# A three-stage transformer kernel: the one-off setup of its weights, in another order

**Profiler page.** How to read it: one execution, slowest core, us unless ns; L and a number is a source line. 1 busy time by engine, 2 the same in 40 slices (tenths; PEclk the granted TensorE clock), 3 DMA queues, 4 the chain that set the end, 5 groups by cost and what they waited for, 6 DMA issues and landing times.

```text
span 823.2 us, 18887 instructions
## 1 busy us (share of the span) xinstructions
PE 673.1 (82%) x7618; PEld 472.2 (57%) x7634; DVE 564.5 (69%) x1215; ACT 434.3 (53%) x1230; POOL 212.0 (26%) x399
## 2 busy tenths in 40 slices
PE   0849758898789888998799868988799788966894
PEld 0536444766467655766467645766476656743552
DVE  0596638666875689567966779567956696656755
ACT  0103716484575737483647547482748365754722
POOL 0307224202540153112520254014410353003300
PEclk9969978999999999999999999999999999998997
DMA  8400560036201451056103621155104700353000
GB/s 324 169 1 3 175 239 22 1 130 226 81 18 54 158 207 35 2 168 249 34 2 113 222 85 35 34 172 213 34 2 154 259 14 2 90 204 129 6 1 14
DMA packets 42395, 83.98 MB, mean 102 GB/s; under 512 B 3003, under 2 KB 6596, under 8 KB 41668
## 3 DMA queue, kind: packets, MB, share of 16 engines
q1 hardware_dynamic: 41268, 79.29, 28.0%
q10 hardware_dynamic: 1040, 3.49, 1.1%
HBM read 46.98 MB, written 35.79 MB: 101 GB/s over the span
## 4 chain that ended last, share of the span: by engine, by line
PE 41%; DVE 24%; DMA 15%; ACT 11%; issue 6%; POOL 2%; SPq 0%; POOLq 0%; ACTq 0%; DVEq 0%
DMA pg<-turned 9%; PE big L568 7%; PE small L568 7%; PE big L585 7%; DMA turned<-pst 6%; PE small L729 5%; DVE var L1330 5%; DVE an L1374 4%; ACT pst L1001 3%; PE small L714 3%; ACT ot L1089 2%; PE big L662 2%; DVE mx L1295 1%; ACT sqb L1021 1%; PE small L684 1%
## 5 line engine op out<-in xcount | busy, mean ns | idle before, releaser
L1001 ACT ACTIVATE pst<-big,nb 128x256 f32<-128x256 f32 x256 | 117.9, 474 | 32.0 <-DVE nb L1298 32.0
L1295 DVE TENSOR_REDUCE mx<-big 128x4 f32<-128x1024 f32 x64 | 78.3, 1223 | 52.4 <-PE big L585 51.7
L662 PEld LDWEIGHTS big<-pst,pg 64*64 64x64 f32 x4096 | 67.9, 140 | 52.7 <-DVE an L1374 31.7
L662 PE MATMUL big<-pst,pg 64*64 64x64 f32 x4096 | 75.2, 227 | 23.8 <-DVE an L1374 14.3
L1021 ACT ACTIVATE sqb<-big 128x1024 f32<-128x1024 f32 x64 | 65.1, 1019 | 31.1 <-PE big L662 29.6
L1374 DVE TENSOR_TENSOR an<-big,rstd 128x1024 f32<-128x1024 f32 x64 | 78.3, 1224 | 2.2
L1330 DVE TENSOR_REDUCE var<-sqb 128x64 f32<-128x1024 f32 x64 | 77.3, 1210 | 2.2 <-ACT sqb L1021 2.2
L585 PE MATMUL big<-qk_t 64*128 64x256 f32 x512 | 72.6, 402 | 3.8 <-ACT qk_t L984 3.7
L714 PE MATMUL small<-an,v 128*64 128x130 f32 (+1 forms) x768 | 55.5, 285 | 21.2 <-ACT ot L1089 20.5
L684 PE MATMUL small<-w_qkv,xnv 128*128 128x512 f32 x128 | 64.9, 630 | 8.3 <-DVE h L1476 5.6
L568 PE MATMUL small<-xnt,w_qkv 128*128 128x256 f32 x256 | 63.8, 392 | 0.0
(11 more groups left out here) (210 smaller groups left out, 1244.9 us busy)
## 6 DMA issues: line engine op xcount, KB each, us to landing
turned<-pst SPq DMA_DIRECT2D x128, 257.0 KB
pg<-turned SPq DMA_DIRECT2D x16, 2056.0 KB, 11.0
w_qkv<-in_w_qkv SPq DMA_DIRECT2D x1, 3072.0 KB
xt<-in_x_t SPq DMA_DIRECT2D x8, 256.0 KB, 2.9
xr<-in_x_tok SPq DMA_DIRECT2D x8, 256.0 KB, 2.8
out<-h SPq DMA_DIRECT2D x16, 128.0 KB
an<-in_gate_t ACTq DMA_DIRECT2D x1, 1024.0 KB, 7.5
an<-in_up_t ACTq DMA_DIRECT2D x1, 1024.0 KB, 10.2
```

The lines of the kernel that those rows point to most:

```text
L662: last = mm(mix_place(n)[half[0]:half[1], k_hi * 512 + i * 64:k_hi * 512 + (i + 1) * 64], pg[rows, ib, j], w_rows[rows, it, ib, :], start= ...
L1001: last = A(pst[:, g % 2, h % GH, it * T:(it + 1) * T], big[p % 2][:, (j * TT + it) * T:(j * TT + it + 1) * T], ACT.Exp, bias=nb[:, h, it:i ...
L1295: V.reduce_max(mx[:, hs, :], big[p % 2][:, :].rearrange("p (h t l) -> p h t l", h=2, t=TT), AX)\
```

**Old kernel.**

| | before |
|---|---|
| median of 3 runs | 833.09 us (826.8 to 837.37) |
| profiled execution, its own time | 825.0 us |
| its span | 823.2 us |
| mean granted TensorE clock | 0.955 of full speed |
| TensorE matmul busy | 673.1 us (82%) |
| VectorE busy | 564.5 us (69%) |
| ScalarE busy | 434.3 us (53%) |
| GpSimd busy | 212.0 us (26%) |
| chain that ended last, by engine | PE 41%, DVE 24%, DMA 15%, ACT 11%, issue 6%, POOL 2% |

**Computes.**

```python
ew = exp(w_bias * local_mask); ek = exp(k)                      # token mixer
y = sigmoid(q) * (ew @ (ek * v)) / (ew @ ek)
h = layernorm(y @ out_w + out_b + x)
h = concatenate([cls_tok, h], axis=1)                           # the class token is the same for all images
...
q, k, v = split(layernorm(h) @ w_qkv)                           # 16 heads of 64
attn = softmax(q @ k.T * scale)
attn = einsum('bhij,hg->bgij', attn, reattn_w)                  # heads mixed
attn = (attn - mean_g) * rsqrt(var_g + 1e-3) * gamma + beta     # normalized over the heads
h = h + (attn @ v) @ w_out + b_out
...
scale = 1 / clip(mean(abs(w)), 1e-5)                            # each FFN weight, one mean for the whole matrix
wq = clip(round(w * scale), -1, 1) / scale
h = h + ffn(layernorm(h), w_gate, w_up, w_down)
```

**Change tried.** Six things are moved or altered.

- The three sums over the FFN's weights (`weight_sum`) stand in VectorE's program between the steps of image 0's mixer, and the step "mean" follows right after that mixer; the matmul for their totals is ahead of `mixer_turn`.
- The centring of the mixing matrix and the class token's own score stand between the score pairs (after pair 1 and pair 0); the class score's maximum moves behind pair 0 for every image.
- The class token's key row is copied to SBUF by ScalarE, as its query row is, and VectorE reads the copy.
- TensorE's class value products come after the scores, and their product with w_out after the sums of mixer 1; the products of VectorE for them follow the scores as well.
- TensorE waits for u_q, and no longer only for "mean", ahead of the class scores.
- `sel`, `vbt` and the rows beside them lie in `ot` and no longer in `pg`, and the first gather no longer waits for them.

The step lists of the semaphores, which follow the new order, are left out here.

```diff
         an_flat = an[:].rearrange("p t a c b -> p t (a c b)")
         raw = [an_flat[:, t_, a:a + 8 * T].rearrange("p (a m) -> p a m", m=T) for t_, a in ((0, 0), (0, 8 * T), (1, 0))]
-        sel = pg[:, 0, 0:HP * H].rearrange("p (a g) -> p a g", a=HP)
-        vbt = pg[:, 1, 0:HP * (H + 1)].rearrange("p (a g) -> p a g", a=HP)
-        v_gamma = pg[:, 2, 0:HP]
-        last_row, b_out_row = pg[0:1, 3, 0:H + 1], pg[0:1, 4, 0:M]
+        sel = ot[:, 0, 0:HP * H].rearrange("p (a g) -> p a g", a=HP)
+        vbt = ot[:, 1, 0:HP * (H + 1)].rearrange("p (a g) -> p a g", a=HP)
+        v_gamma = ot[:, 2, 0:HP]
+        last_row, b_out_row = ot[0:1, 3, 0:H + 1], ot[0:1, 4, 0:M]
         w_scale = y0[:, 1, 0:3]
         cls_norm, cls_t = hold[:, 1, :], xnv
...
             def gather(b):
-                if is_(b, 0):
-                    sp.wait_ge(setup_pe.sem, setup_pe.at(0, "z"))
-                else:
+                if not is_(b, 0):
                     sp.wait_ge(pe_r.sem, pe_r.at(b - 1, ("r", NMIX - 1)))
                 for s in s_sh[0] + s_sh[1]:
...
                         pe.wait_ge(dve_r.sem, dve_r.at(b - 1, ("a", NMIX - 3)))
+                    else:
+                        pe.wait_ge(setup_dve.sem, setup_dve.at(0, ("uq", 1)))
                     for it in range(TT):
                         for c in range(MC):
...
                         pe.wait_ge(ff["dve"].sem, ff["dve"].at(b - 1, ("o", 0)))
+                    else:
+                        pe.wait_ge(setup_dve.sem, setup_dve.at(0, "z"))
                 elif (tt, hf) == (0, 1):
...
                                   cls_t[:, c, 0:1], start=(c == 0), stop=(c == MC - 1))
                 last.then_inc(setup_pe.sem, 1)
+
+            def setup_class_out():
                 pe.wait_ge(setup_dve.sem, setup_dve.at(0, "vbt"))
                 for p in pairs:
...
             mixer_out(0)
             setup_class_qk()
+            setup_totals()
             mixer_turn(0)
-            setup_class_value()
-            setup_totals()
             scores(0, None, lambda: mixer_kv(1, [0]))
             mixer_kv(1, [1])
+            setup_class_value()
             turn_class(0)
             mixer_q(1)
             mixer_sums(1)
+            setup_class_out()
             mixer_out(1)
             begin_mixing(0)
...
             act.wait_ge(setup_pe.sem, setup_pe.at(0, "q"))
             A(v[:, 0, :], big[0][:, :], ACT.Copy).then_inc(setup_act.sem, 1)
+            act.wait_ge(setup_pe.sem, setup_pe.at(0, "k"))
+            A(v[:, 1, :], big[1][:, :], ACT.Copy).then_inc(setup_act.sem, 1)
             mixer_turned(0)
             scores(0)
...
                     .then_inc(dve_s.sem, 1)
                 V.tensor_copy(sqc[:, 0:T], big[1][0:H, 64:64 + T]).then_inc(dve_s.sem, 1)
-                dve.wait_ge(dve_s.sem, dve_s.at(b, "sq"))
-                V.reduce_max(mq[:, 0:1], sqc[:], AX).then_inc(dve_s.sem, 1)
-                dve.wait_ge(dve_s.sem, dve_s.at(b, "mq"))
-                V.tensor_scalar(nq[:, 0:1], mq[:, 0:1], -SCALE, None, ALU.mult).then_inc(dve_s.sem, 1)
                 if first:
                     first()
+
+                def class_maximum():
+                    dve.wait_ge(dve_s.sem, dve_s.at(b, "sq"))
+                    if is_(b, 0):
+                        dve.wait_ge(setup_dve.sem, setup_dve.at(0, "scc"))
+                    V.reduce_max(mq[:, 0:1], sqc[:], AX).then_inc(dve_s.sem, 1)
+                    dve.wait_ge(dve_s.sem, dve_s.at(b, "mq"))
+                    V.tensor_scalar(nq[:, 0:1], mq[:, 0:1], -SCALE, None, ALU.mult).then_inc(dve_s.sem, 1)
                 def total(p):
...
                     if p in between:
                         between[p]()
+                    if p == 0:
+                        class_maximum()
                 total(HP - 1)
                 finish_group(NGRP - 1)
...
             dve.wait_ge(setup_pe.sem, setup_pe.at(0, "ct"))
             then(V.tensor_copy(cls_t[:, :, 0:P], bank[3][:, 0:MC * P].rearrange("p (c l) -> p c l", c=MC)))
+            def weight_sum(i):
+                if i == 0:
+                    dve.wait_ge(s_w3, 16 * len(SETUP_FFN))
+                then(V.tensor_reduce(w_mean[:, i:i + 1], raw[i], mybir.AxisListType.XY, ALU.add,
+                                     apply_absolute_value=True))
+
+            def centre_weights():
+                then(V.reduce_sum(mix_mean, mix_rep, AX))
+                done("rm")
+                then(V.tensor_scalar(mix_mean, mix_mean, 1.0 / H, None, ALU.mult))
+                done("rms")
+                then(V.tensor_scalar(mix_rep, mix_rep, mix_mean, None, ALU.subtract))
+                done("ctr")
+                then(V.tensor_tensor(w_mix[:].rearrange("p (k g) -> p k g", g=H),
+                                     mix_rep.unsqueeze(1).to_broadcast([P, QH, H]),
+                                     kd.unsqueeze(2).to_broadcast([P, QH, H]), ALU.mult))
+                then(V.reduce_sum(mix16_mean, mix16, AX))
+                done("rm16")
+                then(V.tensor_scalar(mix16_mean, mix16_mean, 1.0 / H, None, ALU.mult))
+                done("rms16")
+                then(V.tensor_scalar(w_mix16[:], mix16, mix16_mean, -0.5, ALU.subtract, ALU.mult))
+
+            weight_sum(0)
             mixer_y(0)
+            weight_sum(1)
             mixer_out(0)
             mixer_first_norm(0)
+            weight_sum(2)
             mixer_stats(0)
             mixer_norm(0)
-
-            then(V.reduce_sum(mix_mean, mix_rep, AX))
-            done("rm")
-            then(V.tensor_scalar(mix_mean, mix_mean, 1.0 / H, None, ALU.mult))
-            done("rms")
-            then(V.tensor_scalar(mix_rep, mix_rep, mix_mean, None, ALU.subtract))
-            done("ctr")
-            then(V.tensor_tensor(w_mix[:].rearrange("p (k g) -> p k g", g=H),
-                                 mix_rep.unsqueeze(1).to_broadcast([P, QH, H]),
-                                 kd.unsqueeze(2).to_broadcast([P, QH, H]), ALU.mult))
-            then(V.reduce_sum(mix16_mean, mix16, AX))
-            done("rm16")
-            then(V.tensor_scalar(mix16_mean, mix16_mean, 1.0 / H, None, ALU.mult))
-            done("rms16")
-            then(V.tensor_scalar(w_mix16[:], mix16, mix16_mean, -0.5, ALU.subtract, ALU.mult))
+            dve.wait_ge(setup_pe.sem, setup_pe.at(0, "tot"))
+            then(V.tensor_scalar(w_mean[:], bank[3][:, M:M + 3], 1.0 / (FI * M), None, ALU.mult))
+            done("mean")
+            then(V.tensor_scalar(w_mean[:], w_mean[:], QEPS, None, ALU.max))
+            done("meanc")
+            then(V.reciprocal(w_scale, w_mean[:]))
             prod = sqb[:, 0, :]
             prod_h = prod.rearrange("p (h d) -> p h d", d=DH)
-            for name, row, off, u in (("uk", v[:, 0, :], INNER, u_k), ("uq", big[1][:, :], 0, u_q)):
+            for name, row, off, u in (("uk", v[:, 0, :], INNER, u_k), ("uq", v[:, 1, :], 0, u_q)):
                 if name == "uk":
                     dve.wait_ge(setup_act.sem, setup_act.at(0, "qc"))
                 else:
-                    dve.wait_ge(setup_pe.sem, setup_pe.at(0, "k"))
+                    dve.wait_ge(setup_act.sem, setup_act.at(0, "kc"))
                 for c in range(MC):
                     if (name, c) != ("uk", 0):
...
                     done((name + "p", c))
                     then(V.reduce_sum(u[:, c, :], prod_h, AX))
-            done(("uq", 1))
-            then(V.tensor_tensor(prod, v[:, 0, :], big[1][:, :], ALU.mult))
-            done("scp")
-            then(V.reduce_sum(s32[:, 0, :], prod_h, AX))
-            done("scr")
-            then(V.tensor_tensor(s32[0:H, 1, :], s32[0:H, 0, :], ident[0:H, 0:H], ALU.mult))
-            done("scd")
-            then(V.reduce_sum(sqc[:, T:T + 1], s32[0:H, 1, :], AX))
-
-            dve.wait_ge(s_w, 16 * len(SETUP_SP))
+            def class_score():
+                done(("uq", 1))
+                then(V.tensor_tensor(prod, v[:, 0, :], v[:, 1, :], ALU.mult))
+                done("scp")
+                then(V.reduce_sum(s32[:, 0, :], prod_h, AX))
+                done("scr")
+                then(V.tensor_tensor(s32[0:H, 1, :], s32[0:H, 0, :], ident[0:H, 0:H], ALU.mult))
+                done("scd")
+                then(V.reduce_sum(sqc[:, T:T + 1], s32[0:H, 1, :], AX))
+
+            scores(0, None, {0: class_score, 1: centre_weights}, lambda: mixer_in(1))
             dve.wait_ge(setup_pe.sem, setup_pe.at(0, "v"))
             then(V.tensor_tensor(v_gamma, bank[3][:, 0:HP], gamma[:], ALU.mult))
             then(V.tensor_tensor(vbt[:, :, H], bank[3][:, 0:HP], beta[:], ALU.mult))
             done("vg")
             then(V.tensor_tensor(vbt[:, :, 0:H], sel, v_gamma.unsqueeze(2).to_broadcast([P, HP, H]), ALU.mult))
-            dve.wait_ge(s_w3, 16 * len(SETUP_FFN))
-            for i in range(3):
-                then(V.tensor_reduce(w_mean[:, i:i + 1], raw[i], mybir.AxisListType.XY, ALU.add,
```

(22 more changed lines are left out.)

**Effect.** Run time went down by 1.3%.

The changed kernel took 819.14 us (median of 4 runs, 817.08 to 825.84) against 830.09 us before, a ratio of 0.9871 with a 95% interval of 0.9827 to 0.9916: 11 us, or 7 to 14 by the interval. A second set of runs on another chip gave 820.14 us against 826.33 us, a ratio of 0.9893 (0.9832 to 0.9954). The page of the changed kernel begins so; its profiled execution took 820.33 us.

The account below looks back on a forecast made before the run. VectorE was taken to set the order at the setup's end, the gather's second half the time behind the scores. 13.3 less 3.3 gives 10 us; with 833.09 in the upper half of a wide spread, 822 us, range 811 to 831.

Parts of the forecast that it names:

- The sums fit into the mixer's pauses: Image 0's mixer on VectorE: weight sums, 2.2 us each, go into pauses such as the 2.73 us one; cost some 0.3 us.
- Class scores from 67.2 to near 54 us: Setup: first query-key product runs during the u_k and u_q products, so class scores start earlier; about 13 us won.
- A net loss of 2.5 to 3 us to the rounding: GpSimd's weight rounding, now from near 44 us, makes VectorE wait in u products (2 us) and pairs 0 and 1.
- The clock, some 0.5 us: TensorE's clock falls while it waits in the setup; some 0.5 us lost.
- Behind the scores everything fits: Class value products (4.9 us) and w_out chain fit into VectorE's gap at the gather, so the gain is kept.
- The move of the class maximum behind the first pair in the later images: Images other than image 0: the maximum only moves behind pair 0; counted as nothing.

**Why the prediction was right, and which terms were off.**

The forecast was 822 us with a range of 811 to 831 and a gain of about 10 us; the kernel took 819.1 us, 11 us less than before. The main cause is the one that was named: the weight sums and the class token's own score on VectorE and the w_out chain on TensorE stood ahead of the first scores without feeding them. With them moved, VectorE read the class scores at 61.0 us instead of 69.2, and the first gather (it brings in the rows from which the heads are mixed) was issued 7.8 us earlier, 8.4 in a second trace. Counted from the mixer's end, that is, from the start of the second normalization in image 0's mixer, the class scores were read 10.9 us sooner and the gather was issued 10.6 us sooner (9.5 in the second trace).

What the forecast did not say is how the parts depend on each other. The sums and the chain ran at the same time, 6.67 us on VectorE beside 6.22 us on TensorE. With the sums alone put back ahead of the scores, the kernel took 830.5 us, no different from before (ratio 0.9996, interval 0.9957 to 1.0034). With the chain alone put back it took 823.0 us (ratio 0.9918, interval 0.9890 to 0.9946). Counted from the mixer's end, either kernel read the class scores 3.4 us sooner than the kernel before, about what the class score and the centring of the mixing matrix free, which stayed moved in both. What the second one won beyond that came from elsewhere: the rounding on GpSimd was over when its class scores were read, at 69.5 us, and from there to the gather it took 35.1 us instead of 38.4. So the gain needs the move of the sums. What the chain's move adds is 2.8 to 3.9 us between the mixer's end and the gather; in the whole times, with their intervals overlapping (0.9918 against 0.9871 and 0.9893 for the full change), it is not shown.

Point by point:

- *The sums fit into the mixer's pauses at a cost of 0.3 us.* Right in size: from the end of the loads to the mixer's end it took 22.65 us before, 22.92 us in the second trace of the change, and 22.60 to 22.66 in three more kernels with the sums in the same places. The first trace had 25.16 us, with two mixer products that took longer. Whether the sums make that more frequent is open: without them in the pauses the output product took 2.41 us in one trace and 3.43 in another, with them 1.99 to 3.78.
- *Class scores from 67.2 to near 54 us, 13 us won.* The size was nearly right: counted from the mixer's end the class scores began 12.7 us sooner. They began at 57.3 us in the first trace (55.6 in the second) mainly because the mixer ended late there; products with two inputs from SBUF beside the rounding, which took up to 1.63 us instead of 1.21, did the rest.
- *A net loss of 2.5 to 3 us to the rounding, which now meets the u products and the first two pairs, where the class score also stands.* This term failed: as a net loss it is near nothing. The rounding does cost that much: with it moved behind the scores, 2.8 us less passed up to the gather. (In the u products it was 1 us and not the 2 estimated, since GpSimd bore most of the waiting, 2.87 us for an instruction of 1.97.) But the kernel before lost as much to it among its pairs: from the class scores to the gather it took 38.4 us, and 35.1 where the rounding was over by then, even with the class score among the pairs. With TensorE's clock kept up, that stretch took 37.1 us after the change, no longer than before.
- *The clock, some 0.5 us.* This term failed: it was about 3 us. TensorE waited 7.9 us for u_q, the granted clock was 0.54 of full speed in the 8.8 us after that, near the lower of its two levels (1.2 GHz of 2.4), and the class scores and first dot products took 5.9 us (1.89, 1.89 and 2.08) instead of 3.2. When TensorE was given the first product four times over, it came out of the wait at full clock, and the gather was issued 3.4 us sooner, counted from the mixer's end. Part of that is luck in how VectorE met the rounding; with the rounding out of the way as well, the same edit won 2.95 us.
- *Behind the scores everything fits.* Right: the w_out chain ran at 98.9 us, under VectorE's reciprocal and the rows' travel, and the 7.8 us at the gather's issue were 7.8 us where its second half is used.

So the sum came out near by luck, for two errors that cancel: the rounding's net loss was about 2.8 us too high and the clock about 2.5 us too low. With rounding and clock both taken out of the way the stretch from the mixer's end to the gather is 49.7 us, 16.3 less than before the change, where 13.3 was forecast: 12.7 of them up to the class scores, and 3.6 behind, where the pairs also lose the waits beside the rounding that they had before. Against it the two costs took 5.8 us where 3.3 were forecast; 10.6 us are left in that stretch, of which the first trace lost 2.5 to a mixer that ended late. These figures are from one trace of each kernel, and two traces of the change differ by 1.1 us in this stretch. That 822 us was 3 us above the result is the median of the kernel before, 833.09 us when the forecast was made and 830.09 us beside the change.

The move of the class maximum behind the first pair in the later images was counted as nothing. No run isolates it. The stretch from the first to the eighth gather was 627.1 us in the one trace before and 629.9 to 634.6 us in seven traces of kernels with the maximum moved: no gain is seen, and a small cost is not excluded. The one trace before is of an execution of 825.0 us, 5 us under the median of that kernel, so the stretch may be shorter there than it mostly is.

**What to carry to other kernels.**

Before moving one piece of work off the path, look for what runs beside it on another engine: a piece that hides behind another frees next to nothing until both are moved. Here the way to the class scores was 3.4 us shorter with either of the two put back, which other moved work accounts for, and 10.9 us shorter with both moved. When a piece of work is shifted onto other work, as the rounding was, price what it cost at its old place too. When a wait of TensorE is moved and not removed, price the matmuls right behind it at the lower clock, and see whether useful work, or a repeated product, can stand in the wait. And read a change in a setup at a fixed event behind it, such as the first gather's issue: single executions differ by as much as such a change is worth.

**What the runs showed of the hardware.**

**A wait between GpSimd and VectorE is not shown as idle time.** In these traces it lies inside the instruction's own duration, on either side. A VectorE product of two SBUF tensors took 1.21 us alone, 1.63 and 2.93 us when it met a rounding, and the rounding took 2.87 us instead of 1.97 when it met the product; reductions with one input stayed at 1.22 us beside it. The Trainium skill says so of the two engines on its page "SBUF — State Buffer", section "Who interferes with whom": a VectorE instruction with two SBUF inputs and a GpSimd instruction that reads SBUF can't run together, and which of them waits goes by the order of issue. The traces here agree, 2.93 us in one order and 2.82 us for the rounding in the other.

**The clock fell at different places in executions of the same code.** The mixer's output product (eight matmuls of 128x256) took 3.78 us in one trace of the change and 2.52 us in another, after waits of 3.97 and 3.32 us; the granted clock from 32 to 36 us was 0.50 in the first and 0.63 in the second. In three other kernels with the same mixer code it took 1.99 us after waits of 3.51 to 3.55 us, at 1.00. What decides it at that place no run here isolates.
